# Two-layer sequence model on one core: order of pair products and decays in layer 0, and dt from unsplit fp32 values

### What does this kernel compute?

```python
xn = (x - mu) * jax.lax.rsqrt(var + LN_EPS) * ln_w + ln_b
zxbcdt = xn @ in_proj_w.T                       # 512 z, 640 xBC, 8 dt columns
z, xBC, dt = ...
xBC = silu(conv1d(xBC, conv_w, 4 taps) + conv_b)
xs, Bm, Cm = ...                                # 8 heads of 64, state of 64
dt = jax.nn.softplus(dt + dt_bias);  A = -jnp.exp(A_log)
# _ssd(xs * dt, dt * A, Bm, Cm):
Y_diag = jnp.einsum('bcln,bcsn,bhcls,bcshp->bclhp', Cq, Bq, Lmat, X)
decay_states = jnp.exp(A_cum[..., -1:] - A_cum)
states = jnp.einsum('bcln,bhcl,bclhp->bchpn', Bq, decay_states, X)
Y_off = jnp.einsum('bcln,bchpn,bhcl->bclhp', Cq, prev, jnp.exp(A_cum))
y = y + D_skip * xs
yg = y * silu(z);  yg = yg * rsqrt(mean(yg ** 2) + RMS_EPS) * norm_w
return x + yg @ out_proj_w.T
```

### Which lines change?

The eight dt columns of the input weights are loaded once more and kept as unsplit fp32 (`w_dt`). The dt products read `xn_t` and `w_dt` directly, two for each chunk of tokens instead of six, and stand between the six products of the first conv block. The pair products and the transposes of B move to step 4a, ahead of the decays, which move to 4b; the two swap their banks. ScalarE copies the pairs right behind the last silu and takes the decays' exponential in 4b, behind the copy and the square of the last gated rows. VectorE's state weights follow to 4b.

```diff
--- before.py
+++ after.py
@@ -55,7 +55,7 @@
 NO_TOKEN = float(SEQS * SEQ * 16)
 
 
-L0_COLS, L0_SPLIT_COLS, L1_COLS = 29824, 13600, 43200
+L0_COLS, L0_SPLIT_COLS, L1_COLS = 29840, 13600, 43200
 
 LN_EPS = 1e-5
 RMS0_EPS = 1e-5
@@ -244,6 +244,7 @@
     w_a = cut.take(KD, ER)
     w_g = cut.take(KD, E0)
     w_b = cut.take(D)
+    w_dt = cut.take(KD, HEADS)
     spare = cut.take(1)
 
     vec = cut.take(2 * KD + CONV_BLOCKS * (TAPS + 1) + INNER // P)
@@ -323,7 +324,7 @@
 
 
     conv_order = [CONV_BLOCKS - 1] + list(range(XS_BLOCKS))
-    front = banks("front", bank[0:2], [f"xn{k}" for k in range(KD)] + ["dt"] + [f"conv{m}" for m in conv_order] + ["decays", "cb"])
+    front = banks("front", bank[0:2], [f"xn{k}" for k in range(KD)] + ["dt"] + [f"conv{m}" for m in conv_order] + ["cb", "decays"])
     ssd_uses = ["b_tok", "xs0", "z0"]
     for j in range(TILES):
         if j + 1 < TILES:
@@ -366,7 +367,7 @@
     var2_ready, rstd2_ready, x2_ready = count("var2_ready", 1), count("rstd2_ready", 1), count("x2_ready", 1, 1)
 
     block = ctx.enter_context(nc.Block())
-    LOADS = 10
+    LOADS = 11
 
     STEPS = ["start"] + [f"{j}{part}" for j in range(TILES) for part in "ab"] + ["4a", "4b", "4c", "4d"]
 
@@ -401,6 +402,7 @@
         sp.dma_start(w_a, dram["w_a"].rearrange("(k p) n -> p k n", p=P)).then_inc(ready, 16)
         sp.dma_start(w_g, dram["w_g"].rearrange("(k p) n -> p k n", p=P)).then_inc(ready, 16)
         sp.dma_start(w_b, dram["w_b"]).then_inc(ready, 16)
+        sp.dma_start(w_dt, dram["w_in"].rearrange("(k p) n -> p k n", p=P)[:, :, INNER + CONV:]).then_inc(ready, 16)
         sp.dma_start(d_skip, dram["d_skip"].partition_broadcast(P)).then_inc(ready, 16)
         sp.dma_start(own_first, dram["own_first"]).then_inc(ready, 16)
         sp.dma_start(rows_of[:, TILES:, 0:D], x_tiles[:, TILES:]).then_inc(x_rest, 16)
@@ -600,14 +602,15 @@
                     act.wait_ge(first_made, 1 + TILES)
                 nc.scalar.copy(run[0:RUN_LO + HEADS].rearrange("p j l -> p (j l)"), seg_rows[0:RUN_LO + HEADS]).then_inc(run_ready.sem, 1)
 
+            def last_silu():
+                silu(4)
+                ps = front.read(act, s, "cb")
+                front.drain(nc.scalar.copy(gm.rearrange("p j l -> p (j l)"), ps[:]), "cb")
+
             def decays_out():
-                silu(4)
-
                 ps = front.read(act, s, "decays")
                 front.drain(nc.scalar.activation(ex.rearrange("p a j h -> p (a j h)"), ps[:, 0:3 * TILES * HEADS], ACT.Exp),
                             "decays")
-                ps = front.read(act, s, "cb")
-                front.drain(nc.scalar.copy(gm.rearrange("p j l -> p (j l)"), ps[:]), "cb")
 
             def first_chunk():
                 ps = ssd.read(act, s, "b_tok")
@@ -616,7 +619,7 @@
                 exp_segments(s, 0)
 
             return {"1a": norm_out, "1b": lambda: first_tap(0), "2a": dt_exp, "2b": lambda: silus(0, 2, 2),
-                    "3a": run_out, "3b": lambda: silus(2, 4, 4), "4a": decays_out, "4c": first_chunk}
+                    "3a": run_out, "3b": lambda: silus(2, 4, 4), "4a": last_silu, "4b": decays_out, "4c": first_chunk}
 
         def ssd_stage(s):
             def yg_out(j):
@@ -806,7 +809,7 @@
                 front_chain.end()
 
             return {"start": norm, "0b": normed, "1a": split, "1b": dt_in, "2a": lambda: other_taps(1), "2b": dt_out, "3a": run_rest,
-                    "3b": lambda: other_taps(4), "4a": state_weights, "4c": first_multiply}
+                    "3b": lambda: other_taps(4), "4b": state_weights, "4c": first_multiply}
 
         def ssd_stage(s):
             def residual(j):
@@ -972,25 +975,38 @@
                     pe.wait_ge(made, 2 + INNER // P)
                     pe.wait_ge(w_split, 4)
 
+            def conv_pairs(m):
+                c = slice(INNER + m * P, INNER + (m + 1) * P)
+                return [(a, b) for k in range(KD)
+                        for a, b in ((w_hi[:, k, c], xn_hi[:, s.par, k]), (w_hi[:, k, c], xn_lo[:, s.par, k]),
+                                     (w_lo[:, k, c], xn_hi[:, s.par, k]))]
+
             def conv_in(n):
                 m = conv_order[n]
                 ps = front.open(pe, s, f"conv{m}")
-                c = slice(INNER + m * P, INNER + (m + 1) * P)
-                ins = split_product(ps[:], [(w_hi[:, k, c], w_lo[:, k, c]) for k in range(KD)],
-                                    [(xn_hi[:, s.par, k], xn_lo[:, s.par, k]) for k in range(KD)])
+                pairs = conv_pairs(m)
+                for i, (a, b) in enumerate(pairs):
+                    ins = mm(ps[:], a, b, start=(i == 0), stop=(i + 1 == len(pairs)))
                 front.fill(ins, f"conv{m}")
 
             def dt_in():
-                pe.wait_ge(xn_split.sem, xn_split.upto(s))
+                for k in range(KD):
+                    front.taken(pe, s, f"xn{k}")
                 ps = front.open(pe, s, "dt")
-                c = slice(INNER + CONV, PROJ)
+                conv = front.open(pe, s, f"conv{conv_order[0]}")
+                pairs = conv_pairs(conv_order[0])
                 for j in range(TILES):
-                    t = slice(j * P, (j + 1) * P)
-                    ins = split_product(ps[:, j * HEADS:(j + 1) * HEADS],
-                                        [(xn_hi[:, s.par, k, t], xn_lo[:, s.par, k, t]) for k in range(KD)],
-                                        [(w_hi[:, k, c], w_lo[:, k, c]) for k in range(KD)])
-                front.fill(ins, "dt")
-                conv_in(0)
+                    for k in range(KD):
+                        ins = mm(ps[:, j * HEADS:(j + 1) * HEADS], xn_t[:, k, j * P:(j + 1) * P], w_dt[:, k],
+                                 start=(k == 0), stop=(k == KD - 1))
+                    if j + 1 == TILES:
+                        front.fill(ins, "dt")
+                    if j == 0:
+                        pe.wait_ge(xn_split.sem, xn_split.upto(s))
+                    else:
+                        for i in range(2 * j - 2, 2 * j):
+                            ins = mm(conv[:], *pairs[i], start=(i == 0), stop=(i + 1 == len(pairs)))
+                front.fill(ins, f"conv{conv_order[0]}")
 
             def decays_in():
                 ps = front.open(pe, s, "decays")
@@ -1018,18 +1034,19 @@
                     ins = mm(ps[:, t], b_rows[:, t], c_t[0:STATE, s.par, t], start=True, stop=True)
                 front.fill(ins, "cb")
 
-            def first_chunk():
                 ps = ssd.open(pe, s, "b_tok")
                 for j in range(TILES):
                     ins = nc.tensor.transpose(ps[:, j * P:(j + 1) * P], xbc[:, s.par, CONV_BLOCKS - 1, j * P:(j + 1) * P], ident)
                 ssd.fill(ins, "b_tok")
+
+            def first_chunk():
                 pe.wait_ge(xbc_ready.sem, xbc_ready.upto(s))
                 xs_in(s, 0)
                 segments(s, 0)
                 gate_in(s, 0)
 
             return {"1a": norm_in, "1b": dt_in, "2a": lambda: conv_in(1), "2b": lambda: conv_in(2), "3a": rows_in,
-                    "3b": lambda: conv_in(4), "4a": decays_in, "4b": pairs_in, "4c": first_chunk}
+                    "3b": lambda: conv_in(4), "4a": pairs_in, "4b": decays_in, "4c": first_chunk}
 
         def ssd_stage(s):
             def turned(j):
```

### What did one profiled run look like?

One profiled execution on the slowest core, in us unless ns is written; L12 is line 12 of the kernel. 1 busy time (PEld: TensorE's weight loads), 2 busy tenths in 40 slices (PEclk: granted clock), 3 DMA queues, 4 the chain that ended last, 5 costly groups with the idle time before them and its releaser, 6 DMA issues. The chain is left out here.

```text
span 1236.8 us, 17717 instructions
## 1 busy us (share of the span) xinstructions
PE 1009.9 (82%) x5184; PEld 788.6 (64%) x5185; DVE 817.2 (66%) x1852; ACT 546.4 (44%) x775; POOL 521.9 (42%) x490
## 2 busy tenths in 40 slices
PE   2788897989889797989627788887637999999996
PEld 2556675767667575766513344444536889999996
DVE  3556687775868778586448999999842445554554
ACT  2444445354444535445126556554214344444441
POOL 2142626243262635337125767888730222222222
PEclk9778998997889899899758889888667999999998
DMA  6100000000000000000061000000025611111110
GB/s 231 23 1 14 1 14 1 5 11 0 14 0 14 1 5 10 0 14 1 0 214 64 1 1 18 17 17 17 31 73 195 223 48 34 34 34 41 33 34 5
DMA packets 31012, 46.16 MB, mean 37 GB/s; under 512 B 4653, under 2 KB 24750, under 8 KB 30704
## 3 DMA queue, kind: packets, MB, share of 16 engines
q1 hardware_dynamic: 21360, 31.47, 8.7%
q10 hardware_dynamic: 6192, 5.68, 1.9%
q0 software_dynamic: 3408, 8.43, 1.9%
HBM read 34.38 MB, written 11.05 MB: 37 GB/s over the span
## 5 line engine op out<-in xcount | busy, mean ns | idle before, releaser
L933 PE MATMUL l_bank<-l_split 128*128 128x512 f32 (+1 forms) x624 | 151.5, 387 | 10.3 <-DVE l_split L789 7.0
L2057 PE MATMUL moe_hidden<-l_buffers,xres 128*128 128x128 f32 x1248 | 148.6, 278 | 0.6 <-ACT xres L1988 0.6
L2057 PEld LDWEIGHTS moe_hidden<-l_buffers,xres 128*128 128x128 f32 x1248 | 145.2, 195 | 1.0 <-ACT xres L1988 1.0
L2066 PE MATMUL moe_out<-l_buffers 128*128 x624 | 141.0, 379 | 0.0
L933 PEld LDWEIGHTS l_bank<-l_split 128*128 128x128 f32 x624 | 112.0, 208 | 39.4 <-issue 15.4
L2066 PEld LDWEIGHTS moe_out<-l_buffers 128*128 128x128 f32 x624 | 115.6, 190 | 14.2
L1756 PE MATMUL l_bank<-l_buffers 128*128 128x512 f32 x192 | 102.7, 686 | 23.0 <-DVE l_buffers L1570 11.5
L742 DVE SCALAR_TENSOR_TENSOR l_buffers<-l_bank,l_buffers 128x511 f32<-128x511 f32 (+2 forms) x120 | 89.0, 748 | 37.0 <-ACT l_buffers L577 34.2
L1994 ACT ACTIVATE l_buffers<-l_buffers 128x1024 f32<-128x1024 f32 x39 | 41.2, 1057 | 159.2 <-DVE l_buffers L2012 159.2
L1958 POOL TENSOR_TENSOR l_buffers<-l_buffers 128x1 f32<-128x1 f32 x39 | 22.2, 570 | 186.8 <-DVE l_buffers L2028 186.8
L1046 PE MATMUL l_bank<-l_buffers 128*128 128x256 f32 x256 | 76.8, 452 | 18.4 <-ACT l_buffers L624 14.1
(11 more groups left out here) (263 smaller groups left out, 2192.2 us busy)
## 6 DMA issues: line engine op xcount, KB each, us to landing
l_buffers<-in_w SPq DMA_DIRECT2D x16, 1024.0 KB, 6.2
l_buffers<-slots ACTq DMA_DIRECT2D x39, 129.0 KB, 2.2
xres<-in_x SPq DMA_DIRECT2D x1, 3584.0 KB, 17.0
l_buffers<-in_w_in SPq DMA_DIRECT2D x1, 1160.0 KB, 8.1
l_buffers<-in_tables SPq DMA_DIRECT2D x1, 1032.0 KB, 6.5
l_buffers<-l_buffers SPq DMA_DIRECT2D x8, 128.0 KB, 2.2
l_split<-l_own_hi SPq DMA_DIRECT2D x8, 128.0 KB
l_split<-l_own_lo SPq DMA_DIRECT2D x8, 128.0 KB
```

What stands on the lines that cost most here:

```text
L933: ins = mm(ps, a, b, start=(i == 0), stop=(i + 1 == len(pairs)))
L2057: ins = mm(hidden_t[s.par][:, f * P:(f + 1) * P], w1_now[:, s.par, k * FF + f * P:k * FF + (f + 1) * P], x_t[:, s.par, k], start=(k == 0), ...
L2066: ins = mm(outs[s.par][:, 0:D], h_t[:, s.par, f], weights[:, bass.ds(e * EXPERT_COLS + (KD * FF + f * D), D)], start=(f == 0), stop=(f == ...
```

### How long did it take before?

| | before |
|---|---|
| time, median of 3 runs | 1239.4 us (1239.17 to 1240.91) |
| the profiled execution's own time | 1238.62 us |
| its span | 1236.8 us |
| TensorE matmul busy | 1009.9 us (82%) |
| TensorE weight load busy | 788.6 us (64%) |
| VectorE busy | 817.2 us (66%) |
| ScalarE busy | 546.4 us (44%) |
| GpSimd busy | 521.9 us (42%) |
| mean granted TensorE clock | 0.888 |

### What happened to the run time?

New time over old: 0.9768, so faster.

The changed kernel takes 1210.72 us, the median of 4 runs (1208.94 to 1214.48), against 1239.98 us for the kernel before, measured with it. The ratio is 0.9768, with a 95% interval of 0.9743 to 0.9793: 29 us less.

The account below looks back on a forecast made before the run. TensorE's in-order stream was taken to bound layer 0: 3 us at dt and 2 us at the tail, times 8 sequences, is 40 us; a quarter off leaves 31 us, so 1208 us, 8 in 10 between 1192 and 1226 us.

Parts of the forecast that it names:

- TensorE's order bounds layer 0, and the rest is untouched: Layer 0: shortening or unblocking TensorE's in-order stream moves the end, about 72 us a sequence; layer 1 and experts aren't touched.
- Three microseconds at dt: dt products, each sequence: eight unsplit for 24 save 2.1 us, and 1.3 us more if the clock holds; counted as 3 us.
- If the clock holds because the narrow products now stand between 512-column ones: Conv products at dt: mixing narrow products with wide ones may keep TensorE's clock up, worth 1.3 us more a sequence.
- The tail: Pairs and turned B in the first wait, exponential behind the copy: output product 1.3 us earlier, about a microsecond of transposes gone.
- Two microseconds a sequence at the tail: Sequence's tail: gain counted as 2 us a sequence, capped by VectorE's residual chain.
- with the clock as an upside: Sequence's tail: the clock's recovery, up to 1.9 us, left as upside beyond the counted 2 us.
- The cap by VectorE's residual: Sequence's tail: VectorE's residual has its own chain and caps the gain, counted as 2 us.
- A quarter off for waits and clock elsewhere: Whole sum of 40 us: a quarter off for waits that VectorE's chains refill and clock that falls elsewhere, leaving 31 us.
- The way to the other side: Later exponential holds VectorE ahead of expert norm and last residual, clock falls anyway: 0.8 us lost per sequence, about 1246 us; slower 0.04.

### Why the time fell by 29 us, and what the prediction had wrong

The main cause has two parts. The first, in the traces the larger (18.4 us against 11.4 us), is that eight unsplit products for dt, 16 narrow matmul instructions, take the place of 24: TensorE's clock no longer falls behind them, and the first conv block ends sooner. With this part alone the kernel took 1224.3 us against 1240.5. The second is that ScalarE's table load and the decays' exponential stand behind the copy of the last turned rows and no longer ahead of it. With the whole change but the exponential ahead of the copy again the kernel took 1218.7 us instead of 1210.7.

To place the gain, each sequence was cut at four events: TensorE's transposes of the normalised rows, VectorE's read of dt, its first conv tap, and the end of its last. "The taps' stretch" is the third piece, and "the tail" is what lies between the last tap and the next transposes.

The prediction was 1208 us, a gain of 31 us from 3 us per sequence at dt and 2 us at the tail, less a quarter. The measured time is 1210.7 us, a gain of 29 us and within the range of 1192 to 1226 us. (A quarter off 40 us leaves 30 us and not 31, which changes nothing here.) Point by point:

- **TensorE's order bounds layer 0, and the rest is untouched: right for the rest, and for layer 0 up to the taps.** Layer 1 starts 29.6 us earlier, and what follows takes 598.7 us before and 599.7 us after. In one sequence TensorE was busy without a gap from the transposes to the first tap, before and after. In the tail it wasn't: it was busy for 18.2 of 24.1 us before and 15.1 of 21.4 us after, and the next transposes wait for VectorE's norm.
- **Three microseconds at dt: the place was right, the size too high.** In sum of eight sequences, 12.4 us were saved between dt and the first conv tap and 6.0 us in the taps' stretch behind it, together 18.4 us, 2.3 us a sequence. Two terms made it too high. The forecast priced eight unsplit products at 0.9 us from a row of 16 that took 1.84 us, but that row is itself eight products, as each unsplit one is two instructions. Up to the start of the product behind them, 16 such instructions take 1.70 us at full clock and the 24 split ones 2.59 us, so about 0.9 us is saved, not 2.1: at full clock the first tap came 2.38 us behind dt before and 1.45 us after. And the clock was low behind dt in only five of the eight sequences of the kernel before (0.53 to 0.58 in four, 0.76 in one), where the sum had charged all eight. Eight times 0.93 us is 7.4 us; the other 11 us of the 18.4 are mostly clock, 5.0 us ahead of the first tap (0.8 us of them in the first sequence, where the clock was 1.00 in both kernels) and 6.0 us in the taps' stretch, where a clock of 0.88 to 0.89 instead of 1.00 made 32.8 to 32.9 us of 30.6 in two sequences. The read of dt itself comes no sooner, 11.88 us and 11.91 us after the transposes at full clock: four conv products now stand ahead of the last dt products.
- **"If the clock holds because the narrow products now stand between 512-column ones": this step failed.** With the same eight products standing together ahead of all conv products, the clock stayed at 1.00 behind dt in all eight sequences, and the first tap came at the same 13.37 us. With 24 split products mixed with the conv's it fell to 0.50 in two of eight, and the kernel took 1221.6 us. In every profile with the unsplit products, mixed or not, it held (five kernels, 40 of 40 sequences); in the two with 24 split ones together it fell in 5 and 6 of 8. Taking the unsplit products instead of the 24 holds the clock; mixing alone doesn't, though the fall was rarer with it. So the clock held, as the forecast had hoped, but not for its reason; that part was luck. Whether it is the number of narrow instructions or their fp32 values wasn't tested apart.
- **The tail: the exponential was named rightly, the pairs wrongly credited.** The sum counted the pairs and the turned B leaving TensorE's stream as part of the gain. With the exponential moved and TensorE's order left as it was, the kernel took 1208.4 us, and TensorE still waited 1.36 us for the taps ahead of the pairs. With the pairs moved and the exponential ahead of the copy, the tail was 160.4 us in seven sequences, where it had been 161.1 us. So the wait for the taps had mostly hidden the longer one behind it. By the medians the pairs' move is worth between -2.3 us (1210.7 against 1208.4) and 5.6 us (1218.7 against 1224.3, VectorE's state weights moved too), so a few microseconds of gain aren't ruled out. The start of the output product moved by 1.57 us (3.25 to 1.68 us behind the taps), which is the table load of 1.28 us and the exponential of 0.25 us.
- **Two microseconds a sequence at the tail, with the clock as an upside: the sum is nearly right, but it came another way.** It was 10.6 us in seven sequences, 1.5 us each on average. The exponential's place is the cause: in the three kernels with the exponential ahead of the copy the seven tails took 160.4 to 161.8 us, in the five with it behind 148.5 to 153.8 us. But it isn't the 1.57 us of the earlier start, passed on in each sequence. In the third to seventh sequence of all eight kernels, the tails with a mean clock of 0.92 took 21.4 to 22.0 us with the exponential ahead (five tails) and 21.3 to 22.2 us with it behind (eleven): nothing is gained there. The gain lies in tails in which the clock stays low. It was 0.79 or less in 8 of 15 tails with the exponential ahead, which took 23.8 to 24.6 us, and in 1 of 25 with it behind. The rest lies in the first two sequences, where the pipeline fills: there the changed kernel had 4.4 of its 10.6 us. What holds the clock in these tails wasn't tested, and five of the 25 took 24.0 to 24.3 us at 0.93 all the same. As far as these tails show, then, the earlier start brought mostly clock, which the forecast had left out of its 2 us as an upside.
- **The cap by VectorE's residual: right.** It is seen where the clock recovered: the output product took about 2 us instead of 3.46 to 3.78 us in five of the last seven sequences, and the next gate product then waited for VectorE's residual. That wait is new, 10.7 us in five places after and none before.

The waits view of TensorE (who waited for whom: total, times, longest) between 60 and 600 us shows this, first before, then after:

```profile
PE l_bank L969 <- DVE l_buffers L710: 23.0, 7, 4.6
PE l_bank L1046 <- ACT l_buffers L624: 14.1, 8, 2.0
PE l_bank L1018 <- DVE l_buffers L742: 10.1, 7, 1.7
```

```profile
PE l_bank L972 <- DVE l_buffers L713: 22.3, 7, 4.2
PE l_bank L936 <- DVE l_buffers L818: 10.7, 5, 2.5
...
PE l_bank L1063 <- ACT l_buffers L627: 6.2, 8, 0.9
PE l_bank L1016 <- DVE l_buffers L745: 3.1, 7, 1.2
```

The output product's wait for ScalarE's copy (second row, then third) fell from 14.1 to 6.2 us, the wait for the last taps from 10.1 to 3.1 us, and the gate's wait for the residual (L936 for L818) took 10.7 us of it back. The transposes' wait for VectorE's norm, the longest, hardly changed.

- **A quarter off for waits and clock elsewhere: it made up for the terms that were too high.** The two terms as measured are 18.4 us and, with 0.8 us behind the last sequence, 11.4 us, 29.8 us together, and next to nothing was lost elsewhere (0.4 us between the transposes and dt, 1.0 us in the rest of the program). The forecast came out at 31 us because 40 us were too much and the quarter took that off; that the two came out alike was luck. A wait that VectorE's chain refilled is there, the gate's 10.7 us for the residual, but the 11.4 us of the tail have it in them already.
- **The way to the other side didn't come about.** VectorE's expert norm was to be held by the later exponential. In one sequence it started 4.05 us after the last taps (387.12 us), against 5.78 us before (408.39 us). The change itself had seen to it: VectorE's state weights, which wait for the exponential, moved behind the statistics that this norm needs. Before, the statistics (L699) stood behind the state weights (L801) and started 2.37 us after the taps; after the change (L702) they start 0.63 us after them. First before, then after:

```profile
404.87 0.19 DVE L801 TENSOR_TENSOR l_buffers<-l_buffers 128x32 f32<-128x32 f32 x1 [1.66 <-ACT l_buffers L607]
404.98 1.40 DVE L699 BATCH_NORM_STATS2 l_buffers<-l_buffers 128x6 f32<-128x256 f32 x4
```

```profile
383.70 1.41 DVE L702 BATCH_NORM_STATS2 l_buffers<-l_buffers 128x6 f32<-128x256 f32 x4
...
386.91 0.19 DVE L804 TENSOR_TENSOR l_buffers<-l_buffers 128x32 f32<-128x32 f32 x1 [1.18 <-ACT l_buffers L612]
```

The Trainium skill, page "ScalarE: Activation LUTs", section "What ACT_TABLE_LOAD costs", has about 1283 ns for the load, which these traces show (1.28 us), and a drain of about 1380 ns more for each switch. Here moving the load and the exponential behind the copy brought the start of the product that waited 1.57 us forward, and the exponential starts 0.01 us after the load's end; the measurement decides, and no further drain is seen.

What stays open: executions of one kernel differ by up to 15 us (with the tail's order alone changed: 1218.49 to 1233.73 us). The traces show that the stretch from the transposes to dt takes 11.9 us where its clock is 1.00 and 16.7 us where it is 0.69, in the kernel before as in the one after, and that the pattern of such sequences changes. What sets the pattern wasn't found; the length of TensorE's wait ahead of the transposes doesn't (3.06 us before a slow stretch and 3.29 us before a fast one in the kernel before).

### What carries over to other kernels?

Where a copy or an activation of ScalarE feeds TensorE, look for a function from another table set standing ahead of it: moving it behind lets TensorE go on earlier by the load plus the function, 1.5 us here. What a pass of the loop gains by that is another number: 1.5 us on average here, but nothing in passes in which the clock was the same, and about 2 us where the clock would have stayed low. A run of many narrow products can cost more than its own time, as the wide products behind it ran at half clock here; count its instructions in the trace, not its products in the source, before pricing another form of it. And a wait that comes first in an engine's stream isn't the one to remove if a longer chain ends behind it: moving work into the wait for the taps gained 0.7 to 3.3 us of the tails' 161 us in the traces, and shortening the chain of the copy 8.0 to 9.9 us.

### What did the runs show of the hardware?

- TensorE's granted clock fell while it had no wait: 24 products of 8 columns filled about 2.6 us, TensorE busy for all of 11.88 us up to dt, and the next 3.30 us ran at 0.53, close to 1.2 GHz of 2.4. The Trainium skill, page "TensorE: Matmul & The Clock Gate", section "What's actually happening", puts the clock down to how busy the array has been of late. This case agrees in part: the output product behind TensorE's waits ran at 0.50 before the change, but behind dt the clock fell after a stretch without a wait.
- A narrow instruction of 8 columns cost the same in a split product (24 in 2.59 us, 0.108 us each) as in an unsplit one (16 in 1.70 us, 0.106 us each), counted at full clock up to the start of the next product, but an unsplit product is two of them. So unsplit dt costs two thirds of the three split products that it replaces, not one third.
- VectorE's residual came 6.09 us after the last taps in a sequence of the changed kernel in which the output product took 1.99 us, and 5.35 us after them in one in which it took 3.47 us: the faster product brought the residual no sooner, because the norm ahead of it on VectorE, which starts 4.06 and 4.05 us after the taps, took 2.11 us instead of 1.38 us. GpSimd's next instruction on 512 columns ran beside the slow one and not beside the other, which may be the reason; it wasn't tested. The timeline of the changed kernel in the first of these:

```profile
250.36 2.11 DVE L713 TENSOR_SCALAR xres<-l_buffers 128x256 f32 x4
...
251.17 1.14 POOL L459 TENSOR_TENSOR l_buffers<-l_buffers 128x512 f32<-128x512 f32 x1
...
252.39 0.47 DVE L818 SCALAR_TENSOR_TENSOR l_buffers<-l_bank,l_buffers,xres 128x256 f32<-128x256 f32 x1
```
